# The second part of a two-layer kernel begins 332 steps behind the first instead of 360

**Trace summary.** One profiled execution on the slowest core, in us unless ns is written; L12 is line 12 of the kernel. 1 busy time (PEld: TensorE's weight loads), 2 busy tenths in 40 slices (PEclk: granted clock), 3 DMA queues, 4 the chain that ended last, 5 costly groups with the idle time before them and its releaser, 6 DMA issues.

```text
span 853.0 us, 16241 instructions
## 1 busy us (share of the span) xinstructions
PE 756.1 (89%) x5562; PEld 384.2 (45%) x5562; DVE 556.9 (65%) x1372; ACT 457.1 (54%) x919; POOL 484.8 (57%) x711
## 2 busy tenths in 40 slices
PE   3689899899999999889789799999999999899985
PEld 1224344444444444434344255555655556555511
DVE  4334646445454545446888688878888888778664
ACT  1456656566666576562034565555465565556682
POOL 4544637365656656573753755758566584354452
PEclk9699999999999999999758799999999999999965
DMA  2996747375766666621913233241432424312051
GB/s 80 125 148 70 91 66 77 68 89 75 90 83 75 87 75 88 75 47 41 235 29 46 92 54 123 91 131 71 117 125 94 126 74 116 131 69 108 25 149 49
DMA packets 73490, 76.83 MB, mean 90 GB/s; under 512 B 10473, under 2 KB 66146, under 8 KB 73408
## 3 DMA queue, kind: packets, MB, share of 16 engines
q1 hardware_dynamic: 68896, 70.75, 43.8%
q0 software_dynamic: 3552, 4.24, 1.9%
q10 hardware_dynamic: 960, 0.79, 0.8%
HBM read 13.37 MB, written 6.92 MB: 24 GB/s over the span
## 4 chain that ended last, share of the span: by engine, by line
PE 37%; DVE 8%; issue 4%; ACT 4%; POOL 3%; SPq 3%; DMA 2%; POOLq 0%; ACTq 0%; DVEq 0%
PE ring_mr_pv L1076 7%; PE av_er L1057 5%; PE ring_mr_pv L1035 4%; DVE ffn_stack L1662 4%; PE misc L1117 3%; PE misc L1125 3%; PE ring_mr_pv L1031 3%; ACT q_stack_probs L1285 2%; SPq L730 2%; PE misc L1003 2%; DMA token_list<-token,pos 1%; PE av_er L838 1%; PE misc L1085 1%; DVE prep_project L1653 1%; POOL q_stack_probs L2007 1%
## 5 line engine op out<-in xcount | busy, mean ns | idle before, releaser
L1174 ACT ACTIVATE squares_experts<-ring_mr_pv 128x512 f32<-128x512 f32 x320 | 183.1, 603 | 141.7 <-PE ring_mr_pv L822 135.6
L1285 ACT ACTIVATE q_stack_probs<-av_er 128x512 f32<-128x512 f32 x320 | 175.2, 596 | 140.0 <-PE av_er L1057 138.2
L1662 DVE TENSOR_REDUCE ffn_stack<-ring_mr_pv 128x1 f32<-128x512 f32 (+3 forms) x352 | 206.3, 633 | 18.3 <-PE ring_mr_pv L1035 15.4
L1866 POOL TENSOR_SCALAR_AFFINE_SELECT squares_experts<-squares_experts 128x640 f32<-128x640 f32 (+2 forms) x192 | 86.9, 482 | 125.5 <-ACT squares_experts L1174 125.3
L2007 POOL TENSOR_SCALAR_AFFINE_SELECT q_stack_probs<-q_stack_probs 128x512 f32<-128x512 f32 x128 | 82.4, 664 | 95.5 <-ACT q_stack_probs L1285 94.9
L822 PE MATMUL ring_mr_pv<-q_stack_probs,k_stack_tiles 96*128 96x512 bf16 (+3 forms) x512 | 112.1, 310 | 4.8 <-DMA q_stack_probs<-parts_rows 4.8
L1031 PE MATMUL ring_mr_pv<-mask,ident_b 64*128 64x128 bf16 (+2 forms) x704 | 109.8, 256 | 7.3 <-DVE ffn_stack L1662 6.8
L838 PE MATMUL av_er<-squares_experts,v_ones_stack 128*32 128x512 f32 (+3 forms) x1024 | 96.1, 448 | 6.8 <-POOL squares_experts L1866 6.8
L822 PEld LDWEIGHTS ring_mr_pv<-q_stack_probs,k_stack_tiles 96*128 96x128 bf16 x512 | 46.2, 103 | 80.0 <-issue 42.7
L879 PE MATMUL misc<-xnT_tanh,ffn_stack 128*128 128x512 f32 x96 | 53.9, 644 | 1.5 <-DVE ffn_stack L1380 0.7
L2049 POOL DMA_INDIRECT expert_out<-sg_tile_out,gate_route x39 | 41.7, 1070 | 23.0 <-DVE sg_tile_out L1717 16.0
(11 more groups left out here) (219 smaller groups left out, 1398.6 us busy)
## 6 DMA issues: line engine op xcount, KB each, us to landing
k_stack_tiles<-squares_experts SPq DMA_DIRECT2D x39, 578.0 KB
q_stack_probs<-parts_rows SPq DMA_DIRECT2D x90, 128.0 KB
k_stack_tiles<-parts_rows SPq DMA_DIRECT2D x90, 128.0 KB
prep_project<-prep_project SPq DMA_DIRECT2D x36, 64.0 KB
ffn_stack<-prep_project SPq DMA_DIRECT2D x36, 64.0 KB
x_all<-L_attn_hidden_states SPq DMA_DIRECT2D x8, 256.0 KB, 8.4
rows<-sg_tile_out SPq DMA_DIRECT2D x8, 256.0 KB, 2.3
squares_experts<-L_ffn_W SPq DMA_DIRECT2D x1, 2048.0 KB
```

The costliest lines, as they stand in the source:

```text
L1174: nc.scalar.activation(squares[:, c % 2, slot], ring[:, n % RING], ACT.Square)\
L1285: nc.scalar.activation(probs[:, u % 2, group_at(n)].rearrange("p h q -> p (h q)"), er[:, n % ER], ACT.Exp, scale=EXP_SCALE).then_inc(exp_d ...
L1662: nc.vector.tensor_reduce(maxima[:, i, h0:h0 + heads], mr[:, (MB * b + n) % MR, 0:heads * keys].rearrange("p (h k) -> p h k", h=heads), AX ...
L1866: g.affine_select(out=view, in_=view, compare_op=ALU.is_ge, fill=0.0, base=0, pattern=pattern, channel_multiplier=-1).then_inc(masked1.sem, 1)
```

**Timings so far.**

| | us |
|---|---|
| median of 3 runs | 861.82 |
| lowest, highest | 855.51, 862.21 |
| the profiled execution, its span | 854.77, 853.0 |
| busy: TensorE (PE), VectorE (DVE), ScalarE (ACT), GpSimd (POOL) | 756.1, 556.9, 457.1, 484.8 |

**Task.**

```python
xn = layernorm(x)
# first part: linear attention, 16 heads, phi = outer product, i.e. squared scores, causal
A = (q @ k.T) ** 2 * tril;  o = (A @ v) / (A.sum(-1) + 1e-5);  s = o @ Wo
g = silu(down(silu(gate(xn)) * up(xn)))
x = x + s * g
xn = layernorm(x)
# second part: softmax attention, 16 query heads, 4 key heads, rope, causal
w = softmax(mask(q @ k.T * scale));  s = (w @ v) @ Wout + bout
# top-1 of 8 experts, hidden 512
g = silu(expert[top1](rms_norm(xn)) * top1_score)
x = x + s * g
```

**Change tried.** LAG counts in steps: step g of the first part runs beside step g - 332 of the second. The turn of the maxima of batch 0 (second steps -40 to -1) lies beside first steps 292 to 331. While the first part still has scores, these use banks 0 and 1 of the ring and the maxima banks 2 and 3; afterwards the maxima use banks 0 to 2. A table made ahead gives each use its bank and the use that held it before. The last batch's routing gets steps of its own, the projections of batches 0 and 1 come earlier (turns -3 and -1), the stacks change regions, and the steps of the tile lists and of the first expert tiles are numbered anew from the second part's start.

```diff
-BEHIND = B + 1
+LAG = 332
-SECOND_TURNS = range(-2, B + 1)
-ALL_TURNS = range(-1, B + 1 + BEHIND)
+SECOND_TURNS = range(-3, B + 1)
+ALL_STEPS = range(-STEPS, LAG + STEPS * (B + 1))
...
-LAST_CHOICE_STEPS, LAST_RANK_AT, LAST_PLACE_AT = (0, 1, 8, 9, 10, 11, 12, 13), 7, (11, 12, 13, 14)
+LAST_NORM2_AT, LAST_XN2_AT, LAST_LG_AT = 22, 24, 27
+LAST_CHOICE = [(B, 28 + n) for n in range(6)] + [(B, 39)] + [(B + 1, n) for n in range(5)]
+LAST_EXP, LAST_CUM, LAST_RANK = (B, 33), [(B, 34 + n) for n in range(NB)], (B, 38)
+LAST_PLACE = [(B + 1, 2 + n) for n in range(NB)]
...
+PROJECT_TURN = [-3, -1] + [b - 3 for b in range(2, B)]
+Q_AT = ((2, 6, 10), (0, 2, 4), (16, 18, 21), (16, 18, 21))
+V_AT, STACK_AT, CONSTS_AT = (25, 25, 13, 13), (16, 17, 3, 3), (15, 16, 0)
-FIRST_TILE, LAST_TILE = STEPS + 2, STEPS * (B - 1) - 4
-TABLE_AT, LISTS_AT, FLOAT_AT, TURN_LISTS_AT, FETCH_FROM = 14, 18, 26, 27, 30
+FIRST_TILE, LAST_TILE = STEPS + 18, STEPS * (B - 1) - 4
+ENDS_AT, ZERO_TILES_AT, TABLE_AT, LISTS_AT, FLOAT_AT, TURN_LISTS_AT, FETCH_FROM = 10, 6, 29, 35, 43, 44, 47
...
+def all_steps():
+    return [(divmod(g, STEPS), divmod(g - LAG, STEPS)) for g in ALL_STEPS]
...
+RING_SLOT, RING_BEFORE, _holder = {}, {}, {}
+_maxima = 0
+for (_t1, _step1), (_t2, _step2) in all_steps():
+    _uses = [("square", _t1, _step1)] if batch(_t1) else []
+    if _t2 in SECOND_TURNS and batch(_t2 + 1) and _step2 % 2 == 0:
+        _uses += [("max", _t2 + 1, _n) for _s in (_step2, _step2 + 1) for _n in max_banks(_s)]
+    for _use in _uses:
+        if _use[0] == "square":
+            _slot = _use[2] % (2 if _maxima else RING)
+        else:
+            _slot = 2 + _maxima % 2 if batch(_t1) else _maxima % 3
+            _maxima += 1
+        RING_SLOT[_use], RING_BEFORE[_use] = _slot, _holder.get(_slot)
+        _holder[_slot] = _use
...
+        def held_before(eng, use):
+            if use is not None:
+                kind, b, n = use
+                wait_for(eng, squares_done if kind == "square" else max_done, b, n)
...
         wqk_in = r_prep.take([D, 2, 2 * P])
-        wqk = r_prep.take([D, 2, 2, P])
-        wqk_first = r_prep.take([D, 2, P])
         w_int = r_prep.take([P, 2 * NC + NC, P], I32)
         w_rows = r_prep.take([P, 2 * NC + NC, P])
+        wqk_first = r_prep.take([D, 2, P])
+        r_prep.take([P, 512])
+        wqk = r_prep.take([D, 2, 2, P])
...
-        q_stack = [r.take([P, GH, T], BF16) for r in (r_prep, r_ffn)]
-        k_stack = [r.take([P, KH // 2, T], BF16) for r in (r_prep, r_ffn)]
+        q_stack = [r.take([P, GH, T], BF16) for r in (r_prep, r_parts, r_ffn)]
+        k_stack = [r.take([P, KH // 2, T], BF16) for r in (r_prep, r_parts, r_ffn)]
...
-                if MB * b + n >= MR:
-                    wait_for(pe, max_done, b, n - MR)
-                else:
-                    wait_for(pe, squares_done, B - 1, STEPS - RING + n)
-                bank = mr[:, (MB * b + n) % MR, 0:heads * keys].rearrange("p (h k) -> p h k", h=heads)
+                held_before(pe, RING_BEFORE["max", b, n])
+                bank = ring[:, RING_SLOT["max", b, n], 0:heads * keys].rearrange("p (h k) -> p h k", h=heads)
```

More of the change, by code:

```diff
@@ L91, with of_batch, chosen, counted @@
 CHOICE_STEPS, RANK_AT, PLACE_AT = (0, 1, 11, 12, 13, 14, 15, 16), 10, (14, 16, 18, 21)
-LAST_CHOICE_STEPS, LAST_RANK_AT, LAST_PLACE_AT = (0, 1, 8, 9, 10, 11, 12, 13), 7, (11, 12, 13, 14)
+LAST_NORM2_AT, LAST_XN2_AT, LAST_LG_AT = 22, 24, 27
+LAST_CHOICE = [(B, 28 + n) for n in range(6)] + [(B, 39)] + [(B + 1, n) for n in range(5)]
+LAST_EXP, LAST_CUM, LAST_RANK = (B, 33), [(B, 34 + n) for n in range(NB)], (B, 38)
+LAST_PLACE = [(B + 1, 2 + n) for n in range(NB)]
 CHOICE_OPS = len(LOGIT_STEPS) + len(CHOICE_STEPS)
+assert len(LAST_CHOICE) == CHOICE_OPS
 ONEHOT_OP, PLACED_OP, SCORE_OP = 5, 8, 11
 QK = [(0, 0), (1, 0), (0, 1), (1, 1)]
+def of_batch(b, steps, last):
+    return last if b == B - 1 else steps
+def chosen(t, step):
+    if (t, step) in LAST_CHOICE:
+        return [(B - 1, LAST_CHOICE.index((t, step)))]
+    out = [(t - 1, LOGIT_STEPS.index(step))] if 0 <= t - 1 < B - 1 and step in LOGIT_STEPS else []
+    if 0 <= t - 2 < B - 1 and step in CHOICE_STEPS:
+        out.append((t - 2, len(LOGIT_STEPS) + CHOICE_STEPS.index(step)))
+    return out
+def counted(t, step, steps, last):
+    if (t, step) in last:
+        return [(B - 1, last.index((t, step)))]
+    return [(t - 2, steps.index(step))] if 0 <= t - 2 < B - 1 and step in steps else []
 def quad_of(t, step, back):
@@ L128, in first_events @@
     if batch(t - 1):
[L129 to L132, removed]
+        out += [(kind, t - 1, 0) for kind, at in (("oT1", OT1_AT), ("s1", S1_AT),
+                                                  ("xn2T", of_batch(t - 1, XN2_AT, LAST_XN2_AT)),
+                                                  ("lg", of_batch(t - 1, LG_AT, LAST_LG_AT))) if step == at]
+    out += [("rk", b, 0) for b, _ in counted(t, step, (RANK_AT,), [LAST_RANK])]
     return out
@@ L149, in slot_of @@
                 return slot, col
[L155 to L159, removed]
+PROJECT_TURN = [-3, -1] + [b - 3 for b in range(2, B)]
+Q_AT = ((2, 6, 10), (0, 2, 4), (16, 18, 21), (16, 18, 21))
+SUM_AT = ((8, 14), (6, 8), (24, 25), (24, 25))
+PART1B_AT = ((9, 15), (7, 9), (34, 35), (26, 27))
+SPLIT_AT = ((16, 22), (11, 15), (34, 36), (26, 29))
+V_AT, STACK_AT, CONSTS_AT = (25, 25, 13, 13), (16, 17, 3, 3), (15, 16, 0)
 O_LAST_AT, OT_AT, S_AT, SCALE_S_AT = 6, 9, 12, 15
-FIRST_TILE, LAST_TILE = STEPS + 2, STEPS * (B - 1) - 4
-TABLE_AT, LISTS_AT, FLOAT_AT, TURN_LISTS_AT, FETCH_FROM = 14, 18, 26, 27, 30
+FIRST_TILE, LAST_TILE = STEPS + 18, STEPS * (B - 1) - 4
+ENDS_AT, ZERO_TILES_AT, TABLE_AT, LISTS_AT, FLOAT_AT, TURN_LISTS_AT, FETCH_FROM = 10, 6, 29, 35, 43, 44, 47
 GATHER, TX, TH, PRE, TANH, TM, TY, TADD, SEND, WEIGHTS = -12, 0, 3, 4, 5, 7, 9, 10, 14, 12
@@ L227, in sums_at, with projected @@
     return [(b, UNITS[u][0]) for b, u in weighed(t, step - 1) if UNITS[u][0] == UNITS[u][1]]
[L230 to L234, removed]
+def projected(t, step, at):
+    return [(b, at[min(b, 3)].index(step)) for b in range(B) if PROJECT_TURN[b] == t and step in at[min(b, 3)]]
 def second_events(t, step):
@@ L245, in second_events @@
             out.append(("m", t + 1, i))
-    if t == 0 and step == TURN_LISTS_AT:
+    if STEPS * t + step == TURN_LISTS_AT:
         out.append(("lt", 0, 0))
@@ L256, in second_events @@
             out.append(("o", t, i))
-    for b, k in projected(t, step, Q_AT, LATE_Q_AT):
+    for b, k in projected(t, step, Q_AT):
         out.append(("q", b, k))
-    if batch(t + 2) and step == V_AT:
+    if batch(t + 2) and step == V_AT[min(t + 2, 3)]:
         out.append(("v", t + 2, 0))
@@ L263, in second_events @@
     return out
[L266 to L271, removed]
+def all_steps():
+    return [(divmod(g, STEPS), divmod(g - LAG, STEPS)) for g in ALL_STEPS]
 MISC_USES = []
[L276 to L279, removed]
+for (_t1, _step1), (_t2, _step2) in all_steps():
+    MISC_USES += first_events(_t1, _step1) if _t1 in FIRST_TURNS else []
+    MISC_USES += second_events(_t2, _step2) if _t2 in SECOND_TURNS else []
 MISC_AT = {use: n for n, use in enumerate(MISC_USES)}
 assert len(MISC_AT) == len(MISC_USES)
+RING_SLOT, RING_BEFORE, _holder = {}, {}, {}
+_maxima = 0
+for (_t1, _step1), (_t2, _step2) in all_steps():
+    _uses = [("square", _t1, _step1)] if batch(_t1) else []
[9 more added lines that the diff above has]
+        _holder[_slot] = _use
+        if _slot == RING - 1:
+            WEIGHED_BEFORE = _use
 PER = {"xnT": 1, "qk": 4, "gate": NC, "up": NC, "f": 1, "v1": 1, "outT": QUADS, "oT1": 1, "s1": 1, "xn2T": 1, "lg": 1,
@@ L379, in program @@
         rden1 = sb("rden1", [P, NB, 4])
+        minus_max = sb("minus_max", [H, 2, NB, P], BF16)[:]
+        maxima = sb("maxima", [P, NB, H])[:]
+        rden = sb("rden", [P, KH, KH])[:]
         o_rows1 = sb("o_rows1", [P, NB, D])
@@ L426, in program @@
         k_parts = r_prep.take([KH * HD, 3, T], BF16)
-        q_stack = [r.take([P, GH, T], BF16) for r in (r_prep, r_ffn)]
-        k_stack = [r.take([P, KH // 2, T], BF16) for r in (r_prep, r_ffn)]
-        v_ones = [r.take([P, NB, KH, 32]) for r in (r_prep, r_ffn)]
-        minus_max = r_ffn.take([H, 2, NB, P], BF16)
-        maxima = r_ffn.take([P, NB, H])
+        q_stack = [r.take([P, GH, T], BF16) for r in (r_prep, r_parts, r_ffn)]
+        k_stack = [r.take([P, KH // 2, T], BF16) for r in (r_prep, r_parts, r_ffn)]
+        v_ones = [r.take([P, NB, KH, 32]) for r in (r_prep, r_parts, r_ffn)]
         experts = r_squares.take([P, E, W_COLS])
@@ L437, in program @@
         hid = r_k.take([P, EC, P])
[L438 to L444, removed]
+        sums = r_v.take([P, KH, P])
+        o_rows = r_v.take([P, NB, D])
+        oT = r_v.take([P, T])
+        pre = r_v.take([P, EC, P])
         pre_tanh = r_xnT.take([P, EC, P])
@@ L460, in program @@
         tile_out = r_sg.take([P, IN_RING, D])
-        rden = r_sg.take([P, KH, KH])
```

(85 more changed lines are left out.)

6 lines of the change are left out of this document (1 added, 5 removed).

**Predicted.** TensorE sets the limit from 361 to 486 us: its 107.1 us of work at 97% takes 110 us, 15 less; one or two us come off, which the clock may return, giving 847 us against 861.82, within 835 to 860.

**Outcome.** The kernel now needs 1.9% more time.

The change makes the kernel slower: 874.67 us median (869.83 to 878.53) against 858.66 us for the kernel before, timed beside it (four runs each), a ratio of 1.0187 with a 95% interval of 1.0137 to 1.0236. The profiled execution has a span of 871.5 us, 18.5 us above the 853.0 of before.

A forecast was written before the change was run, and what follows sets the result against it.

The forecast's parts named there:

- Both parts' work at the density of the steady half: From 361 to 486 us: TensorE's 107.1 us of work at 97% takes 110 us, 15 less; VectorE's at 86%, 104 us.
- TensorE's clock gives something back: Between the parts and behind, granted clock 0.64 and 0.71: if it stays up, somewhat more gain, perhaps returning one or two us.
- The routing of the last batch costs one or two us beside the first weights: At the second part's first weights: this routing and having two banks for each stream together take one or two us off.
- The strongest way to the other side: Shared steps: one late maximum holds up all streams, 28 steps stretch from 30 to 58 us; 865 or later; over 1% slower 0.09.

**Why the prediction was wrong.**

I forecast 847 us, faster, from a sum over the 125 us around the meeting of the two parts; the kernel took 874.67, slower by 1.9%. Below, "square n" and "exponential n" are ScalarE's operations, one in each step of the first and of the second part, whose starts mark the steps in a trace.

**The main cause of the measured outcome is a part of the change that the prediction put at nothing: the tables, the token lists and the expert tiles move 15 to 17 steps later in the second part.** The second part begins 28 steps sooner, but the lists need the routing of the last batch, which still needs the end of the first part. In the trace the list gather (GpSimd's fetch of the finished token lists) starts at 472.6 us before and at 498.3 us after, though the second part's first exponential came 6.5 us sooner. Moved alone in the kernel before, these steps made it slower by 1.37% (1.01 to 1.0174), 11.8 us at 863.17. Put back in the change, with the lag at 360 in both kernels compared, they gave 1.5% (ratios 1.0237 and 1.009, intervals apart). The change as a whole costs 1.87%.

It costs in three ways. First and most, the tiles fell on steps where their second product wants a PSUM bank right behind a row of negated maxima. TensorE's waits ahead of it came to 8.1 us for the maxima in the change and 7.9 in the kernel before with the same steps, against 2.3 before, and the exponentials 48 to 319 took 346.7 and 346.9 us against 337.7. The eleven waits for VectorE of over 0.3 us at this place in the change's trace recur at the same three steps of the turn (5, 21 and 27): at 218 / 38 = 5.74 steps for a tile, seven tiles make 40.2 steps, nearly a turn. That the steps decide, and not the closeness, is shown by the kernel before with the same spacing begun at step 42: ratio 0.9988. The lateness alone does not cost it either: in the change with the later tiles at their old steps, exponentials 120 to 319 took 243.3 us, as before (243.6; 253.0 in the change). That the bank is the whole mechanism is not shown: with the tiles five steps later still, these waits were nearly gone, others of TensorE for ScalarE's exponentials took their place (13.0 us against 7.7), and the stretch took 347.3.

Second, the tables' small operations stand in VectorE's order ahead of maxima that TensorE waits for: two waits of 2.74 and 2.43 us in the change, 2.58 and 2.37 in the kernel before with the same steps, where the scores' longest wait for maxima in that turn had been 1.00. Third, and in the change alone, the gather waited 13.44 us on GpSimd for the last batch's stores, at a step where the masks of the diagonal scores stood right behind it; TensorE waited 5.37 us for those. In the kernel before the gather waited nearly as long, 12.02 us, but ahead of masks that were wanted later (TensorE waited 1.51 us). With the gather moved behind the masks the 5.37 us went, exponentials 0 to 48 took 71.0 us for 75.2, and the ratio was 1.0105 instead of 1.0187, with intervals that overlap.

**"Both parts' work at the density of the steady half": wrong.** I divided TensorE's 107.1 us of work between 361 and 486 us by 97%, the busy share of the next stretch, and got 15 us. In the change TensorE was busy 26.02 + 21.07 + 19.69 + 34.52 = 101.3 of the same 125 us, 81%, and 84% of the 48 us behind. The step that failed was to carry the density of the steady half over to a passage of one-time work, where each engine's single order holds pieces that wait on another engine. Nor was there much idle time to win: TensorE had been idle for 17.9 of the 125 us, 8.3 of them in the 48 us between the parts, and the forecast asked for 15. And busy time did not tell how much work that was; a stretch of the kernel before, with TensorE's busy time first behind the length and the granted clock, here the lower of its two levels, third from the end:

```profile
440.00:450.00 10.00, 10.00 (x60) 4.53 (x58) 7.77 (x16) 5.22 (x11) 8.13 (x15) 0.50 0.07 17
```

The Trainium skill ("Trainium Kernel Development and Optimization", section Performance Expectations) calls matmul busy time a bad metric for how close a kernel is to roofline, because matmuls are pipelined; this row agrees with the warning, though by another reason, the clock.

**"TensorE's clock gives something back": right, and small.** Between 415 and 439 us it went from 0.64 to 0.86, and from 439 to 486 from 0.71 to 0.84; but from 486 to 534, where TensorE now waited, it fell from 1.00 to 0.84. Over the whole execution the mean went from 0.933 to 0.937.

**"The routing of the last batch costs one or two us beside the first weights": mis-sized.** Exponentials 0 to 48 took 75.2 us after and 59.3 before. With the old lag and the late lists, so that the last batch's work was out of the turn, they took 61.8 us: that work, with the displaced maxima and stacks, was worth 13.4 us there, the 5.37 us behind the gather among them.

**The strongest way to the other side, two banks holding up all streams alike: right in what it saw, wrong as a cause.** The 28 shared steps did stretch as it said (30 to 58 us; squares 290 to 319 went from 34.6 to 58.7), but what followed them shrank by 37.3 us, so that the meeting of the parts was 13.2 us shorter. What the overlap by itself is worth stays open within limits. With the lag back at 360, no sharing and all else kept, the kernel was not faster: 1.0237 (1.0195 to 1.0279). But that kernel has a stall of TensorE of 12.83 us in the last batch's routing, where the change waits 0.9. Against the kernel before with the late steps alone, which has no such stall, the way from square 290 to exponential 48 is 8.5 us shorter in the change (145.1 for 153.6), and 5.0 us in a variant with the same code up to there (148.6). The forecast had asked 14.8 us of the overlap.

**Also left out of the sum: the earlier projections.** TensorE waited 4.08 and 2.78 us in two places where projections and fills for the second part stood in GpSimd's and ScalarE's order ahead of the first part's masks and squares. Squares 0 to 290 took 335.9 to 341.6 us in the five kernels that have these projections and 327.9 to 333.1 in the three that do not: 3 to 14 us.

The whole costs 1.87% and the late tables, lists and tiles by themselves 1.37%. The 0.5% between them, which the intervals do not tell from nothing, is what the overlap gives less what the projections, the places and the last batch's routing take. How it divides stays open; the projections, the places and the routing were not run apart, and with the lag back at 360 and the late steps put back, the rest of the change cost 0.9% (1.0041 to 1.0138) only with a stall of 12.4 us that the change does not have.

**What to carry to other kernels.**

When a part of a kernel begins sooner, look first for what cannot come sooner with it: whatever needs the last result of the part before slides later against the rest, and on engines with one order of work it takes with it all that stands behind. Price every number that a diff moves, up to the end of the kernel, not only the passage that the change is about. Where a schedule of small pieces is shifted against a periodic one, try the shift by itself in the old kernel: here the same 39 tiles cost nothing at one set of steps and 9 us at another of the same spacing. And look through a control's own trace before you subtract it: the kernel with one number put back had a stall of 12.83 us that neither of the two kernels compared has.

**What the runs showed that I had not expected.**

Four indirect stores of one word per partition, 0.95 to 1.11 us each on GpSimd, were waited for until 13.44 us after the last of them had ended (12.02 us in the kernel before). A wait of nearly the same length cost TensorE 5.37 us in one place of GpSimd's order and 1.51 in the other.

The granted clock rose in one passage and fell in another with the same 5562 matmuls: from 0.64 to 0.86 between the parts, where TensorE came to be busy for 19.69 of 24 us instead of 17.88, and from 1.00 to 0.84 in the 48 us from 486, where it now waited for VectorE and GpSimd and was busy for 40.37 us instead of 46.51.
